# 64-column norm products, a quantised layer worked in halves, and level 1 of the block inversion without filler products

### What does this kernel compute?

```python
# layer 1: gated delta rule, 16 key heads, 32 value heads, chunked; queries and keys are normalised
def _l2norm(x, eps=1e-6): return x * rsqrt((x * x).sum(-1, keepdims=True) + eps)
...
attn = inverse of (identity + strictly lower block)   # solved per chunk
...
# layer 2: quantised gate/up and down products, one expert for each of the 4 batches
def _smooth_quant_linear(x, w):
    amax_x, amax_w = max(abs(x), axis=0), max(abs(w), axis=0)
    s = maximum(sqrt(maximum(amax_x, EPS) / maximum(amax_w, EPS)), EPS)
    xs, ws = x / s, w * s
    x_scale = maximum(max(abs(xs), axis=-1, keepdims=True), EPS) / 127
    w_scale = maximum(max(abs(ws), axis=-1, keepdims=True), EPS) / 127
    x_q = clip(round(xs / x_scale), -127, 127)
    w_q = clip(round(ws / w_scale), -127, 127)
    return x_q @ w_q.T * x_scale * w_scale.T
def _expert_forward(xe, guw, dw):
    gate, up = split(_smooth_quant_linear(xe, guw), 2, axis=-1)
    return _smooth_quant_linear(silu(gate) * up, dw)
```

### What was edited?

In layer 1 each norm product has 64 columns in place of 2, 32 from either triangle of ones, and what reads the sums takes one column of each 32. The filler products of level 1 are gone. In layer 2 the maxima of the first weights move into the layer norm ahead of it; the work goes in halves of two batches; the rows are scaled and shifted where they were turned (rows on the partitions, so each scale is a number per partition) and turned back, in place of the products with diagonals; ScalarE takes the weights' scaling and rounding; the row scales of the result come by a store to DRAM and a load that spreads them to all partitions; and VectorE adds the last four tiles to x.

```diff
-KEEP_FIRST = (4 * P, 2 * P)
+SS_OF_TILE = 64
...
-def layer_norm(k, load=None, clear=()):
+def layer_norm(k, load=None, clear=(), then=None):
...
+            if then is not None:
+                then(dve)
...
-                middle = k.const[:, C_UT + P // 2 - 1:C_LT + P // 2:P]
+                middle = k.const[:, C_UT + P // 2 - SS_OF_TILE // 2:C_UT + P // 2 - SS_OF_TILE // 2 + 2 * P]\
+                    .rearrange("p (w n) -> p w n", w=2)[:, :, 0:SS_OF_TILE // 2]
                 for tile in range(NT):
-                    done = pe.matmul(ps[:, 0, 2 * tile:2 * tile + 2], sq[:, tile, :], middle, start=True, stop=True)
+                    done = pe.matmul(ps[:, 0, SS_OF_TILE * tile:SS_OF_TILE * (tile + 1)], sq[:, tile, :], middle, start=True, stop=True)
                 done.then_inc(ss_ready, 1)
...
-                    if n == 1:
-                        keep_busy(bank(2 * pair + 1), KEEP_FIRST[pair])
-
-            def keep_busy(at, n):
-                pe.matmul(at[:, 0:n], k.c(C_ID), k.xT[:, 0, 0:n], start=True, stop=True)
...
-                dve.tensor_scalar(ss[:].rearrange("p t w -> p (t w)"), ps[:, 0, 0:2 * NT], L2_EPS, None, ALU.add)\
+                dve.tensor_scalar(ss[:].rearrange("p t w -> p (t w)"), ps[:, 0, SS_OF_TILE // 2 - 1:NT * SS_OF_TILE:SS_OF_TILE // 2],
+                                  L2_EPS, None, ALU.add)\
...
+        @block.sync
+        def _(sp):
+            for lin in range(2):
+                sp.wait_ge(sc_ready, lin + 1)
+                sp.dma_start(scales_dram[lin], sc[:, lin, :]).then_inc(row_stored, 16)
+                sp.wait_ge(row_stored, 16 * lin + 16)
+                sp.dma_start(rows[lin][:], scales_dram[lin].rearrange("p t -> (p t)").partition_broadcast(P)).then_inc(row_loaded, 16)
...
-                dve.tensor_tensor(slabs(ws[:])[:, 0:n, :], W[lin], col(s, 0), ALU.mult).then_inc(scaled, 1)
...
-                for q in range(2):
-                    dve.tensor_tensor(diag[:, q, :, :], k.c(C_ID).unsqueeze(1).to_broadcast([P, NT, P]),
-                                      rsc[:, q, :].unsqueeze(2).to_broadcast([P, NT, P]), ALU.mult).then_inc(diag_ready, 1)
-                dve.tensor_tensor(diag_sc[:], k.c(C_ID).unsqueeze(1).to_broadcast([P, NT, P]),
-                                  sc[:, lin, :].unsqueeze(2).to_broadcast([P, NT, P]), ALU.mult).then_inc(diag_ready, 1)
...
+                for h in range(2):
+                    steps.done(dve, dve.tensor_tensor(by_row(own_half(vr, h, kt), kt), by_row(half_of(0, h, kt), kt),
+                                                      rsc[:, 0, h * HT:(h + 1) * HT].unsqueeze(2).to_broadcast([P, HT, kt * P]),
+                                                      ALU.mult))
+                    dve.tensor_scalar(own_half(vr, h, kt), own_half(vr, h, kt), ROUND, ROUND + QMAX, ALU.add, ALU.min)\
+                        .then_inc(v_limited, 1)
+                limit_w(0)
+                quantise_v(0)
+                limit_w(1)
+                quantise_v(1)
...
+                    own_t = slice(NT - TAIL, NT)
+                    dve.tensor_tensor(k.x_res[:, own_t, :], k.x_res[:, own_t, :], mix[:, own_t, :], ALU.add)
...
-            for t in range(NT):
+            for t in range(NT - TAIL):
                 pool.wait_ge(mixed, t + 1)
                 pool.tensor_tensor(k.x_res[:, t, :], k.x_res[:, t, :], mix[:, t, :], ALU.add)
...
+                for q, src, limited, sem in ((0, vr, v_limited, v_back), (1, wr, w_limited, w_back)):
+                    for h in range(2):
+                        pe.wait_ge(limited, 2 * lin + h + 1)
+                        turn_back(q, src, kt, h, sem)
...
+                act.wait_ge(s_ready, lin + 1)
+                for h in range(2):
+                    for c in range(kt):
+                        for b in range(h * HB, (h + 1) * HB):
+                            done = act.activation(ws[:, c, b, :], W[lin][:, c, b, :], ACT.Copy, scale=s[:, 0, c * B + b:c * B + b + 1])
+                    done.then_inc(w_scaled, 1)
+                act.wait_ge(rsc_ready, lin + 1)
+                for h in range(2):
+                    for t in range(HT):
+                        at = slice(t * kt * P, (t + 1) * kt * P)
+                        done = act.activation(own_half(wr, h, kt)[:, at], half_of(1, h, kt)[:, at], ACT.Identity,
+                                              bias=shift[:, 0:1], scale=rsc[:, 1, h * HT + t:h * HT + t + 1])
+                    done.then_inc(w_shifted, 1)
                 if lin == 0:
+                    copy_row(0)
```

More of the change, by code:

```diff
@@ L1257, in quant_layer @@
     ROUND = 1.5 * 2.0 ** 23
+    TAIL, HT, HB = 4, NT // 2, B // 2
     k.ctxT = k.sb("ctxT", [P, B, S])
@@ L1261, in quant_layer @@
         vs, ws = sb("q_vs", [P, KT, B, S]), sb("q_ws", [P, KT, B, S])
+        vr, wr = sb("q_vr", [P, NT * KT * P]), sb("q_wr", [P, NT * KT * P])
         vq, wq = sb("q_vq", [P, KT, B, S], BF16), sb("q_wq", [P, KT, B, S], BF16)
@@ L1265, in quant_layer @@
         top, sc, rsc = (sb("q_" + n, [P, 2, NT]) for n in ("top", "sc", "rsc"))
-        diag, diag_sc = sb("q_diag", [P, 2, NT, P]), sb("q_diag_sc", [P, NT, P])
-        row = sb("q_row", [P, B, S])
+        shift = sb("q_shift", [P, 2])
+        rows = [sb(f"q_row{n}", [P, P * NT]) for n in range(2)]
+        row = [sb(f"q_row_by_tile{n}", [P, NT, P]) for n in range(2)]
         gate, up, sg, a = (sb("q_" + n, [P, B, S]) for n in ("gate", "up", "sg", "a"))
         mix = sb("q_mix", [P, NT, D])
[L1270 to L1275, removed]
+        w_loaded, ratio_ready, root_ready, s_ready, v_scaled, w_scaled, v_turned, w_turned, sc_ready, rsc_ready = (
+            k.sem("q_" + n) for n in ("w_loaded", "ratio_ready", "root_ready", "s_ready", "v_scaled", "w_scaled",
+                                      "v_turned", "w_turned", "sc_ready", "rsc_ready"))
+        row_copied = k.sem("q_row_copied")
+        row_stored, row_loaded, w_shifted, v_limited, w_limited, v_back, w_back, v_quantised, w_quantised = (
+            k.sem("q_" + n) for n in ("row_stored", "row_loaded", "w_shifted", "v_limited", "w_limited", "v_back", "w_back",
+                                      "v_quantised", "w_quantised"))
+        product, gated, silud, mixed = (k.sem("q_" + n) for n in ("product", "gated", "silud", "mixed"))
+        V = [k.xT[:].rearrange("p c (b s) -> p c b s", b=B), a[:].unsqueeze(1)]
+        W = [wT[:], k.ctxT[:].unsqueeze(1)]
         KTS = [KT, 1]
+        scales_dram = nc.dram_tensor("q_scales", [2, P, NT], F32, kind="Internal").ap()
         def load_first(sp):
@@ L1280, in load_first, with weight_maxima, half_of, by_row @@
             sp.dma_start(k.ctxT[:], k.dram["ctxT"]).then_inc(k.ctx_loaded, 16)
-        layer_norm(k, load_first, clear=k.delta_sems)
-        block = own.enter_context(nc.Block())
+        def weight_maxima(dve):
+            dve.wait_ge(w_loaded, 16)
+            dve.tensor_reduce(amax[:, 1, 0:KT * B], wT[:].rearrange("p c b s -> p (c b) s"), AX.X, ALU.max, apply_absolute_value=True)
+            dve.memset(shift[:, 0:1], ROUND)
+            dve.memset(shift[:, 1:2], -ROUND)
+        layer_norm(k, load_first, clear=k.delta_sems, then=weight_maxima)
+        block = own.enter_context(nc.Block())
+        def half_of(q, h, kt):
+            return ps[:, 4 * q + h * kt:4 * q + (h + 1) * kt, :].rearrange("p a n -> p (a n)")
+        def by_row(ap, kt):
+            return ap.rearrange("p (t n) -> p t n", n=kt * P)
+        def by_chunk(ap, kt):
+            return ap.rearrange("p (c n) -> p c n", c=kt)
+        def own_half(ap, h, kt):
+            return ap[:, h * HT * kt * P:(h + 1) * HT * kt * P]
+        def product_at(lin, b, q):
+            if lin == 0:
+                return ps[:, 2 * (b // HB) + q, (b % HB) * S:(b % HB + 1) * S]
+            return ps[:, 2 + 4 * (b // HB) + b % HB, q * D:(q + 1) * D]
+        @block.sync
[5 more added lines that the diff above has]
+                sp.dma_start(rows[lin][:], scales_dram[lin].rearrange("p t -> (p t)").partition_broadcast(P)).then_inc(row_loaded, 16)
         @block.vector
@@ L1287, in _ @@
             steps = k.steps
-            dve.wait_ge(w_loaded, 16)
             dve.wait_ge(k.ctx_loaded, 16)
-            dve.tensor_reduce(amax[:, 1, 0:KT * B], W[0], AX.X, ALU.max, apply_absolute_value=True)
             for lin in range(2):
@@ L1293, in _ @@
                 n = kt * B
-                col = lambda ap, q: ap[:, q, 0:n].unsqueeze(2).to_broadcast([P, n, S])
-                steps.done(dve, dve.tensor_reduce(amax[:, 0, 0:n], V[lin], AX.X, ALU.max, apply_absolute_value=True))
+                flat_v = V[lin].rearrange("p c b s -> p (c b) s")
+                steps.done(dve, dve.tensor_reduce(amax[:, 0, 0:n], flat_v, AX.X, ALU.max, apply_absolute_value=True))
                 steps.done(dve, dve.tensor_scalar(amax[:, :, 0:n], amax[:, :, 0:n], EPS, None, ALU.max))
@@ L1300, in _ @@
                 dve.wait_ge(root_ready, lin + 1)
```

(153 more changed lines are left out.)

### What does the profiler show before the change?

How to read it: one execution, slowest core, us unless ns; L and a number is a source line. 1 busy time by engine, 2 the same in 40 slices (tenths; PEclk the granted TensorE clock), 3 DMA queues, 4 the chain that set the end, 5 groups by cost and what they waited for, 6 DMA issues and landing times. The chain is left out here.

```text
span 1944.8 us, 29203 instructions
## 1 busy us (share of the span) xinstructions
PE 1785.4 (92%) x9780; PEld 1244.6 (64%) x9780; DVE 1257.4 (65%) x3261; ACT 994.2 (51%) x2293; POOL 132.6 (7%) x125
## 2 busy tenths in 40 slices
PE   6899999999999999999999765899999999999897
PEld 4577677667766766776676553555555566776654
DVE  5787788788878778877877658322223644454535
ACT  5676677677767667776766431211111344444411
POOL 1001001100101010010101000100000000000000
PEclk8998899999989889988988887899999999999999
DMA  2101110110111011111101100123322100000010
GB/s 89 33 15 27 38 21 25 34 39 17 30 33 40 12 29 40 18 27 35 39 6 23 23 33 0 56 66 94 94 84 70 30 25 28 14 22 5 20 41 30
DMA packets 135860, 68.19 MB, mean 35 GB/s; under 512 B 109744, under 2 KB 118448, under 8 KB 135472
## 3 DMA queue, kind: packets, MB, share of 16 engines
q1 hardware_dynamic: 135728, 66.45, 13.4%
HBM read 59.01 MB, written 7.41 MB: 34 GB/s over the span
## 5 line engine op out<-in xcount | busy, mean ns | idle before, releaser
L451 PE MATMUL ps<-xT,w_in 128*128 128x512 f32 x512 | 233.0, 604 | 13.3 <-DMA w_in<-in_w_in 7.1
L1485 PE MATMUL ps<-xT,m_w 128*128 128x512 f32 x400 | 180.0, 592 | 1.1 <-PEq L109 1.1
L451 PEld LDWEIGHTS ps<-xT,w_in 128*128 128x128 f32 x512 | 95.5, 193 | 119.2 <-issue 112.4
L1001 DVE SCALAR_TENSOR_TENSOR conv<-raw,conv_cur,conv 128x1020 f32<-128x1020 f32 (+2 forms) x96 | 122.3, 1275 | 43.8 <-ACT conv L759 41.5
L1522 ACT ACTIVATE m_sg<-ps 128x512 f32<-128x512 f32 x50 | 29.9, 597 | 219.3 <-PE ps L1485 219.3
L1565 DVE TENSOR_TENSOR m_mid<-ps,m_weight 128x512 f32<-128x512 f32 x44 | 30.4, 691 | 165.8 <-PE ps L1485 165.8
L1485 PEld LDWEIGHTS ps<-xT,m_w 128*128 128x128 f32 x400 | 75.8, 190 | 75.6 <-issue 73.1
L478 PE MATMUL ps<-w_z,xT 128*128 128x256 f32 x512 | 123.6, 379 | 0.0
L1001 DVE SCALAR_TENSOR_TENSOR vT<-raw,conv_cur,vT 128x1020 f32<-128x1020 f32 (+2 forms) x96 | 122.0, 1271 | 1.7
L638 PE MATMUL ps<-w_out,E 128*128 128x256 f32 x512 | 116.3, 381 | 0.0
L1038 DVE SCALAR_TENSOR_TENSOR Bm<-ps,c_neg,E 128x128 f32<-128x128 f32 x256 | 77.4, 343 | 51.9 <-PE ps L525 45.2
(11 more groups left out here) (295 smaller groups left out, 3847.5 us busy)
## 6 DMA issues: line engine op xcount, KB each, us to landing
m_w<-in_m_w SPq DMA_DIRECT2D x25, 384.0 KB, 3.3
w_in<-in_w_in SPq DMA_DIRECT2D x16, 512.0 KB, 4.0
m_weight<-m_comb_rows SPq DMA_DIRECT2D x20, 256.0 KB, 4.5
x_w<-in_x_w SPq DMA_DIRECT2D x8, 640.0 KB, 3.8
w_z<-in_w_in SPq DMA_DIRECT2D x16, 256.0 KB, 3.1
w_out<-in_w_out SPq DMA_DIRECT2D x16, 256.0 KB, 3.0
d_blocks_out<-blk_uu SPq DMA_DIRECT2D x16, 256.0 KB, 2.2
f_raw<-in_f_w SPq DMA_DIRECT2D x8, 384.0 KB, 3.2
```

Of the source, the lines that this page charges most:

```text
L451: done = pe.matmul(ps[:, 2 * (ct % 2) + h, :], w_in[:, c, ct * P:(ct + 1) * P], k.xT[:, c, h * 512:(h + 1) * 512], start=c == 0, stop=c == ...
L1001: ins = dve.scalar_tensor_tensor(to, src, conv_cur[:, w:w + 1], to, ALU.mult, ALU.add)
L1485: done = pe.matmul(ps[:, 4 + 2 * half + m, :], w_gu[q][:, m, c, :], k.xT[:, c, half * HALF:(half + 1) * HALF], start=c == 0, stop=c == KT - 1)
```

### How long did it take before?

| | us |
|---|---|
| time, median of 3 runs | 1955.32 (1932.37 to 1958.21) |
| profiled execution, its time | 1946.61 |
| profiled execution, span | 1944.8 |
| TensorE busy in it | 1785.4 (92%) |
| VectorE busy | 1257.4 (65%) |
| ScalarE busy | 994.2 (51%) |
| GpSimd busy | 132.6 (7%) |

### Faster or slower?

New time over old: 1.0087, so slower.

| | before | after |
|---|---|---|
| time, median of 20 runs each, us | 1946.61 (1931.53 to 1971.21) | 1965.93 (1945.86 to 1983.38) |
| profiled execution, its time, us | 1946.61 | 1969.49 |
| its span, us | 1944.8 | 1967.6 |
| mean granted clock of it | 0.946 | 0.922 |
| TensorE busy, us | 1785.4 | 1798.3 |

The ratio after to before is 1.0087, with a 95% interval of 1.0053 to 1.0121: the kernel became slower, by 0.9%. The ratio leaves out the runs over 1.5% above the fastest of their kernel (3 before, 4 after), so it is not the quotient of the two medians, 1.0099. The last three lines are cut where ScalarE begins the warm-up of a layer norm (`ln_warm` in the timeline). Of the 22.8 us between the spans of these two executions, layer 1 added 37.1, layer 2 gave back 18.2, and the rest added 4.0.

The account below looks back on a forecast made before the run. The prediction took TensorE's clock to bound layer 1 and a chain, with VectorE busy 58.66 of 74.1 us, to bound layer 2. Its terms summed to 1955 - 15 - 18 = 1922 us, with a range of 1893 to 1946.

Parts of the forecast that it names:

- What bounds layer 1: Layer 1: TensorE, busy 969.92 of 1020 us, sets the pace by its clock; about 60 us lost to the lower level.
- the fillers' removal: Layer 1: fillers end just as the next product's data arrives, so taking them out frees no time by itself.
- The wider norms: Layer 1's norm products: extra columns cost nothing; a quarter of the 60 us lost to the clock comes back, -15 us.
- Layer 2: A chain with VectorE busy 58.66 of 74.1 us; its parts together gain about 18 us.
- up to the row scales: Layer 2, the stage before the diagonals: a gain of 3 us.
- rounding and first product: Layer 2, the first rounding and product: a gain of 6 us.
- the gate: Layer 2, the gate: a gain of 2 us.
- the second linear: Layer 2, the second linear: a gain of 6 us.
- the tail: Layer 2, the tail: a gain of 1.5 us.
- The rival: Without fillers the clock falls every turn, six more falls of 4.7 us; layer 2's gain lost; about 1983 us; slower 0.03.
- the DRAM trip of the scales: Layer 2: the scales' round trip can hold back the product or the mixing, so no more than 18 us was counted.

### Why was the prediction wrong?

The forecast was 1922 us, 33 us less than the kernel before; the measured time was 1965.93 us, 19 us more than it (medians of 20 runs). That the change stayed within 2%, which had a chance of 0.57, was luck: it went the other way. The main cause of the loss is that the two filler products (products that nobody reads) were taken out of level 1 of the block inversion, where TensorE waits in every turn of layer 1: with nothing but them put back into the changed kernel the ratio to the kernel before fell from 1.0087 to 0.9662, and with nothing but them taken out of the kernel before it rose to 1.0255.

- **What bounds layer 1: right.** TensorE's clock sets the pace there. In the trace before, turns (one for each of 16 key heads) in which the clock held at 1.00 lasted 64.8 us on average (5 turns), and those in which it fell, from the norm products on, 69.4 us (9 turns with a measured end).
- **The step that failed: the fillers' removal was charged nothing.** The prediction took a gain of 15 us in layer 1 from the wider norm products, an assumed quarter of the 60 us lost to the low clock, and put the cost of the removal at nothing, since the fillers end just as the next product's data arrives. Layer 1 took 37.1 us more (1149.65 to 1186.71). That the removal by itself frees no time was true and beside the point. In the changed kernel's three turns whose clock never fell, or was back at 1.00 when the norms began, a turn lasted 64.7 to 65.3 us, as long as with the fillers, so these cost nothing while the clock held. What they did was to keep TensorE at work in two waits of level 1, of 1.33 and 0.56 us, that last till VectorE's next blocks arrive. Without them the clock fell ahead of the norms in 13 of 15 turns, in the longer wait or in the products behind it: the granted clock of the last 6 us before the norms was 0.68 to 0.97 there, where it was 1.00 in all 15 turns with the fillers. In one of the 13 it was back at 1.00 when the norms began. In the other twelve the low clock covered the norm products, 3.68 us in place of 2.00, and most of the 12 us behind them, and a turn lasted 71.6 us (11 turns with a measured end). By these means, twelve turns at 6.6 us more, less ten at 4.6 us before, make 33 of the 37.1 us; the other 4 are not placed.
- **The wider norms: right in kind, too small.** With the norms widened alone, the fillers in place, the kernel took 0.9756 of the time before (0.9681 to 0.9832), layer 1 ended 41.6 us earlier, where a gain of 15 was counted, and in none of 15 turns did the clock fall. That the extra columns cost next to nothing held: 2.00 us for 1.95 at a full clock. With the fillers gone the wide norms had little left to hold, as the clock was mostly down when they began: without fillers the kernels with narrow norms and the old layer 2 and with wide norms and the new one differ by 1.0255 - 1.0087 = 1.7%, and about 0.9% of that is layer 2's; the 0.8% left is within the noise of these ratios. The prediction read a fall that comes behind the norms as the norms' doing and did not ask what held the clock up to there.
- **Layer 2: right in the sum, in part by luck.** The forecast of 18 us met 74.03 - 55.82 = 18.2 us, and the kernel before with the new layer 2 alone took 0.9914 of the time. The parts were off both ways and cancelled: up to the row scales 3.3 us for 3; rounding and first product 8.8 for 6; the gate nothing for 2; the second linear 4.6 for 6; the tail 1.6 for 1.5.
- **The rival: the right mechanism at the wrong price.** The prediction named as its strongest way to a slower kernel that the clock falls in every turn without the fillers, gave it 1983 us, and gave slower by over 2% a chance of 3%. It priced six more falls at 4.7 us each. The trace shows two more that lengthened a turn (12 for 10), but each cost 6.6 us in place of 4.6, as it began earlier. The rival also let the DRAM trip of the scales eat layer 2's gain, which did not happen: ScalarE waited 0.83 us for it in the first linear, and layer 2 gained 18.2 us.

The 4.0 us behind layer 2 are not laid to the change: in the six traces, of kernels alike there, that stretch took 720.4 to 725.1 us, without order by fillers, norms or layer 2.

A sentence of the Trainium skill bears on this, from "TensorE: Matmul & The Clock Gate", section "What's actually happening": "the default state is throttled, and activity releases the throttle." The trace agrees as to the release: the clock came back to 1.00 while TensorE was busy without a break (12.00 of 12 us behind the norms); what the default is, no run here shows. The Trainium skill tells, in "TensorE: Matmul & The Clock Gate", section "A second HAM failure mode: psum-queue depth-cycling", of short idle times between groups of products that make the clock go to and fro. The trace agrees in part: in the changed kernel's turn whose norms begin at 525.00 us the idle times ahead of the fall were 0.85 and 1.33 us, but the turn at 667.74 us has idle times of 0.43 and 1.33 us there and no fall, so what decides between the two stays open.

### What carries over to other kernels?

A product that nobody reads may be the one that keeps TensorE's clock up, and then its worth is in the stages behind it: before taking it out, look at the granted clock of the stretch that it stands in, and ask what will hold the clock there when it is gone. Count the falls turn by turn, and see whether each starts ahead of a part or behind it, because a replacement that stands behind the wait can't prevent a fall ahead of it: here the wide norms stood behind the waits, and the clock fell ahead of them in 13 of 15 turns. Try parts that act on the same state apart and together: the wide norms were worth 2.4% with the fillers, and without them about 0.8%, which is within the noise.

### What did the hardware show that was not expected?

- With the fillers and the wide norms no clock fell: in none of 15 turns, in either of two traces, where the kernel before, with narrow norms, had 10 falls and the changed kernel, without the fillers, had 13. With the fillers in place, norm products of 64 columns took TensorE hardly longer than those of 2 (2.00 and 1.95 us) and held the clock where those did not; why is not shown.
- The times of the two kernels without falls lie close (1903.56 to 1907.11 and 1883.60 to 1890.98 us, 4 runs each), where the 13 runs of the kernel before beside them went from 1941.83 to 1966.85 us. The spread goes with the clock: the fastest of these 13 had a mean granted clock of 0.950 and the slowest 0.937. The falls were not counted in these runs.
- ScalarE's copy of 128x1024 f32 that reads the scales out of order took 2.12 and 2.04 us, where in the kernel before a copy of the same size from PSUM, in order, took 1.02 us and an activation of the same size from SBUF, in order, 1.06 us. In the second linear it stands ahead of the mixing, so about 1.2 us of it were on the path.
